# A row scan's transposes written as plain float32 products with the identity in four 64x64 tiles of TensorE

**Profiler page.** One profiled execution on the slowest core, in us unless ns is written; L12 is line 12 of the kernel. 1 busy time (PEld: TensorE's weight loads), 2 busy tenths in 40 slices (PEclk: granted clock), 3 DMA queues, 4 the chain that ended last, 5 costly groups with the idle time before them and its releaser, 6 DMA issues.

```text
span 3437.5 us, 104674 instructions
## 1 busy us (share of the span) xinstructions
PE 3225.1 (94%) x43798; PEld 1675.1 (49%) x43798; DVE 2497.2 (73%) x4717; ACT 2000.6 (58%) x3972; POOL 48.7 (1%) x92
## 2 busy tenths in 40 slices
PE   6999999953799999999999999999999999999998
PEld 2333333333455555555555555555555555555555
DVE  4666566612678877888887878778888788888887
ACT  5666666612366665666665666656666566666665
POOL 1000000000000000000000000000000000000000
PEclk9999999966799999999999999999999999999999
DMA  9999999838778878888888888898888988888886
GB/s 404 419 405 406 409 409 407 341 58 176 233 219 231 228 219 252 249 230 233 226 253 242 230 228 233 237 253 229 235 227 236 266 230 237 237 234 225 238 241 180
DMA packets 1209310, 897.42 MB, mean 261 GB/s; under 512 B 81936, under 2 KB 1165328, under 8 KB 1175952
## 3 DMA queue, kind: packets, MB, share of 16 engines
q1 hardware_dynamic: 1186832, 884.35, 83.9%
q10 hardware_dynamic: 18896, 2.62, 0.6%
q0 software_dynamic: 3120, 3.76, 0.4%
HBM read 584.43 MB, written 306.18 MB: 259 GB/s over the span
## 4 chain that ended last, share of the span: by engine, by line
PE 86%; DMA 8%; DVE 2%; issue 2%; ACTq 1%; SPq 1%; ACT 0%; DVEq 0%
PE ps L585 38%; PE ps L544 15%; PE ps L611 9%; PE ps L411 9%; DMA arena<-in_x_dram 7%; PE ps L564 7%; PE ps L434 2%; PE ps L498 2%; ACTq L670 1%; PE ps L422 1%; PE ps L484 1%; SPq L287 1%; DVE arena L854 0%; DMA modes_out<-arena 0%; DVE arena L850 0%
## 5 line engine op out<-in xcount | busy, mean ns | idle before, releaser
L585 PE MATMUL ps<-arena,conv_w 64*64 64x512 f32 x12288 | 1439.7, 591 | 9.3 <-issue 9.3
L694 ACT ACTIVATE arena<-ps,bias 128x512 f32<-128x512 f32 x1024 | 703.0, 688 | 935.2 <-PE ps L585 876.2
L933 DVE SCALAR_TENSOR_TENSOR arena<-ps,neg_bias,arena 128x512 f32<-128x512 f32 x1022 | 767.2, 751 | 467.1 <-PE ps L585 412.6
L585 PEld LDWEIGHTS ps<-arena,conv_w 64*64 64x64 f32 x12288 | 508.9, 133 | 603.9 <-issue 541.7
L945 DVE TENSOR_TENSOR arena<-ps,arena 128x512 f32<-128x512 f32 x1024 | 655.3, 682 | 15.4 <-PE ps L611 15.3
L544 PE MATMUL ps<-arena,tables 64*64 64x256 f32 x8192 | 568.2, 392 | 19.0 <-DVE arena L923 17.0
L648 ACT ACTIVATE arena<-arena 128x512 f32<-128x512 f32 x640 | 408.8, 645 | 248.0 <-DMA arena<-in_x_dram 248.0
L611 PEld LDWEIGHTS ps<-tables,arena 64*128 64x128 f32 x8192 | 336.8, 138 | 424.7 <-issue 424.5
L411 PE MATMUL ps<-arena,tables 128*64 128x512 f32 x2048 | 487.7, 615 | 54.1 <-DMA arena<-in_x_dram 53.9
L711 ACT ACTIVATE arena<-ps,norm 128x256 f32<-128x256 f32 x1024 | 492.4, 568 | 2.8 <-PE ps L564 2.8
L611 PE MATMUL ps<-tables,arena 64*128 64x64 f32 x8192 | 450.7, 229 | 7.5 <-issue 5.5
(11 more groups left out here) (68 smaller groups left out, 849.3 us busy)
## 6 DMA issues: line engine op xcount, KB each, us to landing
arena<-in_x_dram SPq DMA_DIRECT2D x256, 1024.0 KB, 16.1
arena<-in_x_dram SPq DMA_DIRECT2D x512, 512.0 KB, 6.6
out_dram<-arena SPq DMA_DIRECT2D x256, 512.0 KB, 6.3
out_dram<-arena SPq DMA_DIRECT2D x512, 256.0 KB, 4.0
row_spectra<-arena SPq DMA_DIRECT2D x16, 2048.0 KB, 13.2
arena<-row_spectra SPq DMA_DIRECT2D x64, 512.0 KB, 3.9
arena<-in_L_conv_W_dram SPq DMA_DIRECT2D x128, 32.0 KB, 2.0
arena<-modes_out SPq DMA_DIRECT2D x32, 128.0 KB, 8.8
```

What stands on the lines that cost most here:

```text
L585: last = nc.tensor.matmul(ps[4 + g][to:to + 64, :], conv[rows, m, :], moving(g, m)[rows], start=(m == 0), stop=(m == 2))
L694: nc.scalar.activation(r[g][t % 2], ps[4 + g][:, :], ACT.Relu, bias=bias[:, 0:1]).then_inc(r_done, 1)
L933: nc.vector.scalar_tensor_tensor(u[g][:, :, :, 1:P + 1], ps[4 + g][:, :].rearrange("p (a q j) -> p a q j", a=2, q=2), neg_bias[:, 0:1], gx ...
```

**Timings so far.**

| | before |
|---|---|
| time, median of 3 runs | 3444.55 us (3437.83 to 3448.11) |
| profiled execution: time, span | 3439.27 us, 3437.5 us |
| granted TensorE clock, mean of the span | 0.967 |
| TensorE busy in the span | 3225.1 us (94%), 43,798 matmuls and as many weight loads |
| 1100 to 3420 us (2,320 us of the row scan) | matmuls busy 2292.58 us, weight loads 1245.80 us, VectorE 1868.23 us, ScalarE 1426.80 us, clock 1.00, DMA engines 84% busy |

**Computes.**

```python
# layer 0: the 32x32 lowest modes of a 2-D FFT, mixed over the channels by W, and back
xf = jnp.fft.rfft2(_gn(x), axes=(1, 2))
out_low = jnp.einsum('bxyc,xycd->bxyd', xf[:, :32, :32, :], W.astype(xf.dtype))
...
x = x + jnp.fft.irfft2(out_f, s=(512, 512), axes=(1, 2))
# layer 1: a scan over the 512 image rows, each a convolution of 5 taps along the row
v = _gn(x)
def step(carry, row):
    r = jax.nn.relu(conv_row(row + carry) + b)
    return (r, r)
_, out_rows = lax.scan(step, init, rows_of_v)
x = x + transpose(out_rows, (1, 0, 2, 3))
```

**Patch.** Each transpose of a 64x128 block becomes two plain products, each with a 64x64 half of the block as weights and the same 64x64 identity as the moving operand. The two halves go to the two halves of the output's partitions, so that four products in turn stand in the four 64x64 tiles of TensorE. Outputs, waits and the order of the functions stay.

```diff
             def transpose_x1(n):
...
-                            for jh in range(2):
-                                rows = slice(64 * jh, 64 * jh + 64)
-                                v = x1[c % 4][rows, h, qh, g, 2 * held:2 * held + 2, :].rearrange("p b n -> p (b n)")
-                                last = nc.tensor.transpose(ps[2 + jh][:, at:at + 64], v, ident[rows, rows])
+                            for b2 in range(2):
+                                for jh in range(2):
+                                    rows = slice(64 * jh, 64 * jh + 64)
+                                    last = nc.tensor.matmul(ps[2 + jh][64 * b2:64 * b2 + 64, at:at + 64],
+                                                            x1[c % 4][rows, h, qh, g, 2 * held + b2, :],
+                                                            ident[rows, rows], start=True, stop=True)
...
             def transpose_r(t, g):
...
-                        for bank in range(2):
-                            half = bank ^ g
-                            rows = slice(64 * half, 64 * half + 64)
-                            last = nc.tensor.transpose(ps[6 + bank][:, to:to + 64], r[g][t % 2][rows, at:at + P],
-                                                       ident[rows, rows])
+                        for jh in range(2):
+                            for bank in range(2):
+                                half = bank ^ g
+                                rows = slice(64 * half, 64 * half + 64)
+                                last = nc.tensor.matmul(ps[6 + bank][64 * jh:64 * jh + 64, to:to + 64],
+                                                        r[g][t % 2][rows, at + 64 * jh:at + 64 * jh + 64],
+                                                        ident[rows, rows], start=True, stop=True)
```

**Outcome.** The kernel now needs 29.6% more time.

The changed kernel takes 4,468.69 us (median of 4 runs, 4,461.30 to 4,475.53) against 3,446.33 us of the kernel before in the same comparison: 1.296 times the time, 95% interval 1.2923 to 1.2997, or 1,022 us more. The profiled execution took 4,461.3 us, its span is 4,459.5 us. The forecast was 4,030 us, with a range up to 4,330.

What follows compares the result with a forecast made beforehand. The prediction took TensorE as the limit of the row scan. Doubled transpose time, 1.13 us more in each of 512 rows, added 580 us with nothing removed elsewhere, giving 4,030 us, range 3,790 to 4,330.

Steps and rivals of the forecast that it cites:

- The direction and the bound: In the row scan: TensorE is the limit, its matmuls busy 2,293 of 2,320 us; kernel slower, chance 0.94.
- The count: In each scan row's transposes: 32 matmuls and weight loads become 128, in 32 groups of four tiles instead of 16 pairs.
- The term for the products: In the scan's transposes: 71 ns for each group of four, 1.13 us more a row, 580 us in 512 rows.
- lower case: In the scan's transposes: 58 ns for each group of four, scaled from column_idft's pace, giving 365 us more.
- The small products of the second stage: Second-stage pace taken to bound the issue: 60 ns for four; 154 ns for the 352 with 128 strided weights' columns.
- the second cost: In the row scan: possible "issue" gaps like the second stage's 1.41 and 1.55 us; unsized, only widening the range upwards.

**Why the prediction came out too low.**

**The direction and the bound were right.** The forecast said that TensorE limits the row scan and that each of the 512 rows pays for what the transposes cost. In the changed kernel a clean row (one with no stall of TensorE over 0.6 us and no lower clock) takes 5.315 us where it took 4.742, with VectorE and ScalarE waiting for TensorE.

**The count was right.** It said that 32 pairs of weight load and matmul a row become 128, since a plain float32 product is executed as two matmuls. TensorE's pairs rose by 49,152, which is 96 for each of 512 rows.

**The term for the products was too large.** The forecast took 71 ns for four tiles, the time of two transposes before, and got 580 us. A group of four took 58 ns, the value that column_idft's pace gave when scaled to 64 moving columns, and that the forecast had named as its lower case. The transposing part of a row so grew by 0.72 us (1.86 less 1.14), 369 us in all; `convolve` and `column_idft` gave back about 0.16 us a row, which the forecast had not expected, and 293 us remained. Sized at 58 ns, the same sum would have given about 3,810 us, still further from the 4,469 us measured: the oversized term hid part of the missing one. The small products of the second stage, which the forecast used to bound the pace, were no measure of the scan, which ran at 1.00. Those at 60 ns for four ran at a granted clock of 0.50, the lower level, and those at 154 ns at 0.80 on average; the latter have 64 weight columns and 128 moving ones, where the forecast read 128 weight columns.

**The step that failed is the second cost, left out of the sum.** The forecast saw that the small products of the second stage stopped for 1.4 to 1.6 us after blocks of up to 128 matmuls, and that a row would have 168 pairs instead of 72, but it put this at nothing in the sum and let it only widen the range. It is the main cause of the measured outcome: TensorE waits for its own instructions. They come in packets of 16 KB, 128 pairs each; 384 packets were added, and the scan's idle time without any wait of the program grew from 23 to 501 us, in gaps of which nine in ten end 1.25 to 1.6 us after a packet lands. With the gaps came a lower granted clock, for 245 us of the scan instead of 20, and together what the rows take over clean rows grew by 726 of the 1,022 us.

**That the kernel's own transfers delay the packets is shown by taking these away.** With loads and stores of the scan cut to an eighth or a quarter, and TensorE's program untouched, the changed kernel fell from 4,469 to 3,846 us and the gaps from 501 to 100 us, while the kernel before, cut in the same way, fell by 55 us only. With just one of the two functions changed (120 pairs a row) the loss was 374 us and the gaps 127 us: the last 48 pairs a row did most of the harm. With the products left in two tiles (104 pairs a row over 7.3 us) there was next to no such idle time (under 2 us), though the kernel took 4,701 us, because its products are slower: 116 ns for two tiles.

**What the rows of before could have told.** In the second stage of the kernel before, with the DMA engines 29% busy and TensorE at the lower clock, 128 pairs came about every 3.9 us (14 intervals from 721.55 to 775.61 us). The changed row asks for 128 pairs every 4.05 us of clean work, with busier DMA engines. So the rows of before held the warning that the supply would hardly do, but not the size of the loss. After the change a packet landed every 5.1 us on average and every 3.2 us at the least; this average is the mean row of 6.92 us seen another way (126 pairs of some 170 a row), and no measure of its own of what the supply can do.

The Trainium skill, in "Runtime: NRT & Kernel Launch", section "Instruction fetch mechanics", says that instructions come in blocks of 16 KiB, 256 instructions each, and that crossing a block's end is mostly hidden. The blocks agree with the 384 added packets for 98,304 instructions; that the cost is hidden agrees with the kernel before (23 us) and not with the changed one (501 us).

What stays open: no run separates the idle time from the lower clock in the 726 us. An estimate from the trace: the idle time grew by 478 us, and 225 us more at half the clock cost 112 us at most; some 136 us stand in neither figure. As the ends of matmuls are modelled, the idle time shown can be too short. Nor did a run show which of the loads and stores delay the packets, or where the packets wait.

**What to carry to other kernels.**

Count instructions, not only their work: where TensorE's pairs are short, divide 128 by the pairs per unit of time and compare this with the pace at which packets of instructions arrive while the kernel's own transfers run. Idle time marked "issue" at multiples of one packet's instructions, between matmuls with no wait in the program, is the sign. A rewrite that does the same work in four times as many instructions can lose far more than its busy time shows; here a lower clock came with the loss, for 245 us of the scan.

**What the runs showed of the hardware that was not expected.**

- A group of plain float32 products took 58 ns with 64 weight columns in four tiles and 116 ns with 128 weight columns in two tiles, both with 64 moving columns; transposes with 128 weight columns took 71 ns. The moving columns, equal in all three, can't explain the difference between 58 and 116 ns; no run separates the weight columns from the number of tiles. In the four tiles the moving columns may set the pace as well: `column_idft` took 0.86 us for 16 matmuls with 256 of them, which scaled to 64 gives 54 ns for four. The Trainium skill, "TensorE: Matmul & The Clock Gate", section "LDWEIGHTS (loading the stationary operand)", has a weight load take the columns over 1.2, in ns: 53 and 107 ns as estimates by that page, near the two measured paces for products, and not the 71 ns of the transposes. The records of single weight loads are longer: 135 ns with 64 columns and 188 ns with 128, 53 ns apart, and 138 ns with the 128 of a transpose.
- With four-tile products throughout, `convolve` took 2.59 us a row instead of 2.69 and `column_idft` 0.86 instead of 0.92. With only `transpose_r` changed, the two keep this saving, but the transposing part of a clean row grows by 0.59 us (median), most of the 0.72 us with both functions changed. The tile shape then changes twice a row as it did in the kernel before, but around `transpose_x1`, inside that part. That a change of tile shape costs time would explain both; no run isolates it. The Trainium skill's page "TensorEngine Tiling (Array Packing)", section "Tiling Modes", says that changing the mode drains TensorE; no run here shows such a drain by itself.
